# Unequal token parts in eight experts, earlier weighing of experts 7 and 8, and a second DMA queue at the end

### What does this kernel compute?

```python
x = x + selective_scan_layer(layernorm(x))        # 8 x 256 tokens, 128 channels
h = layernorm(x).reshape(2048, 128)
topk_probs, selected = top_k(softmax(h @ router_weight.T), 2)
# each of 8 experts keeps its 640 heaviest tokens; kept weights are normed
pre  = einsum('ech,edh->ecd', expert_inputs, ff_pre_act_weight)    # 8 x 640 x 128, 512 hidden
gate = einsum('ech,edh->ecd', expert_inputs, gate_weight)
expert_out = einsum('ecd,ehd->ech', pre * silu(gate), ff_post_act_weight)
out = x + zeros((2048, 128)).at[tokens].add(expert_out * kept_w)
```

### What was edited?

Expert 1's token parts become 256 and 384, the others' 384 and 256. In expert 1 VectorE's first token subtraction moves into the third expert's comparisons, and the fourth expert's table moves behind output tiles 3 and 4, with the row indices behind the token subtractions. Expert 7's first two output tiles go to another bank and are weighed ahead of expert 8's token copies, the other three right behind them. In expert 8 the first two tiles are weighed one unit sooner, and the third output tile no longer stands behind the wait for the last hidden unit. Two of the four last loads, and of the stores, are issued by ScalarE.

```diff
--- before.py
+++ after.py
@@ -39,6 +39,7 @@
 QUAD = 32
 PLANES = 3
 PIECES = 4
+EARLY_TILES = 2
 RANK = 64
 CH = 512
 NC = T // CH
@@ -59,8 +60,8 @@
 FC = DFF // P
 CAP = 640
 NQ = CAP // P
-QA = 3
-HALF = CAP // 2
+FIRST_TILES = (2,) + (3,) * (E - 1)
+WIDEST = 3 * P
 EPS_LN = 1e-05
 EPS_W = 1.1920929e-07
 NROUND = 8
@@ -221,7 +222,7 @@
         win_p = sb("win_p", [P, 2, 2, 2, DFF], F32R)
         xe_p = parts[:].rearrange("p s h k n -> p (s h k n)")[:, 0:4 * CAP].rearrange(
             "p (b i n) -> p b i n", b=2, i=2)
-        sg = later(2, HALF)
+        sg = later(2, WIDEST)
         hT = later(2, FC, CAP)
         ye = later(LEAD, NQ, D)
         zero = sb("zero", [P, D])
@@ -316,6 +317,7 @@
         s_in_high = sem("s_in_high")
         s_in_low = sem("s_in_low")
         s_down_tile = sem("s_down_tile")
+        s_first_down = sem("s_first_down")
         s_up = sem("s_up")
         s_silu = sem("s_silu")
         s_hidden = sem("s_hidden")
@@ -370,10 +372,21 @@
 
         xt_flat, xn_flat = (a[:].rearrange("p j d -> p (j d)") for a in (xt, xn))
         out_flat = out.rearrange("(p j) d -> p (j d)", p=P)
+        last_plane = planes[(PLANES - 1) * T:PLANES * T, :].rearrange("(p j) d -> p (j d)", p=P)
 
         def piece(a, k):
 
             return a[:, k * (T // PIECES):(k + 1) * (T // PIECES)]
+
+        def part_of(e, k):
+
+            a = FIRST_TILES[e] * P
+            return slice(0, a) if k == 0 else slice(a, CAP)
+
+        def down_place(e, q):
+
+            at = 7 if e == E - 2 and q < EARLY_TILES else 5 + q // 4
+            return psum[:, at, (q % 4) * P:(q % 4 + 1) * P]
 
         def landed(e):
 
@@ -475,10 +488,9 @@
                                   ).then_inc(s_plane_loaded[k], 16)
 
             sp.wait_ge(s_scattered[(E - 1) % LEAD], landed(E - 1))
-            last_plane = planes[(PLANES - 1) * T:PLANES * T, :].rearrange("(p j) d -> p (j d)", p=P)
-            for k in range(PIECES):
+            for k in range(0, PIECES, 2):
                 nc.sync.dma_start(piece(xn_flat, k), piece(last_plane, k)).then_inc(s_last_plane_loaded[k], 16)
-            for k in range(PIECES):
+            for k in range(0, PIECES, 2):
                 sp.wait_ge(s_summed_up, 3 + k)
                 nc.sync.dma_start(piece(out_flat, k), piece(bbc, k)).then_inc(s_result_stored, 16)
             sp.wait_ge(s_result_stored, 16 * PIECES)
@@ -811,9 +823,9 @@
             def tokens_low(e, b, parts_=(0, 1)):
 
                 for k in parts_:
-                    w, bk, o = ((QA * P, 4, 0), (CAP - QA * P, 6, QA * P))[k]
+                    cs = part_of(e, k)
                     dve.wait_ge(s_xe, 2 * e + k + 1)
-                    v.tensor_tensor(xe_p[:, b, 1, o:o + w], bank(bk, w), xe_p[:, b, 0, o:o + w].bitcast(F32),
+                    v.tensor_tensor(xe_p[:, b, 1, cs], bank(4 + 2 * k, cs.stop - cs.start), xe_p[:, b, 0, cs].bitcast(F32),
                                     ALU.subtract).then_inc(s_xe_low, 1)
 
             def weights_low(e, b, k):
@@ -837,22 +849,21 @@
                     dve.wait_ge(s_silu, e * (2 * FC) + (un + 1))
                     if un == 0 and e > 1:
                         dve.wait_ge(s_down, e - 1)
-                    v.tensor_tensor(hT[:, b, f, half * HALF:(half + 1) * HALF], psum[:, un % 2, 0:HALF],
-                                    sg[:, un % 2, :], ALU.mult).then_inc(s_hidden, 1)
+                    cs = part_of(e, half)
+                    w = cs.stop - cs.start
+                    v.tensor_tensor(hT[:, b, f, cs], psum[:, un % 2, 0:w], sg[:, un % 2, 0:w], ALU.mult).then_inc(s_hidden, 1)
                     if new < E:
                         for j in (range(un * NT // (2 * FC), (un + 1) * NT // (2 * FC)) if e else
                                   range((un - FC) * NT // FC, (un - FC + 1) * NT // FC) if un >= FC else ()):
                             one_hot(new, j)
                 if new < E:
                     columns(new)
-                if e == 0:
-                    gather_rows(new)
                 if e + 1 < E:
                     tokens_low(e + 1, 1 - b)
                     if e:
                         for k in range(2):
                             weights_low(e + 1, 1 - b, k)
-                if e and new < E:
+                if new < E:
                     gather_rows(new)
 
             ch.after()
@@ -866,8 +877,8 @@
                     ins = one_hot(e, j)
                     if e == 0:
                         ins.then_inc(s_first_one_hot, 1)
-                if e == LEAD - 1:
-                    tokens_low(0, 0, (0,))
+                    if e == LEAD - 1 and j == 8:
+                        tokens_low(0, 0, (0,))
                 if e:
                     columns(e)
                 if e < LEAD - 1:
@@ -1082,11 +1093,11 @@
 
             def spread_tokens(e, b, parts_=(0, 1)):
                 for k in parts_:
-                    w, bk, o = ((QA * P, 4, 0), (CAP - QA * P, 6, QA * P))[k]
+                    cs = part_of(e, k)
                     if k == 0 and e > 1:
                         act.wait_ge(s_up, (e - 1) * 2 * FC)
                     act.wait_ge(s_rows_turned, 2 * e + k + 1)
-                    a.activation(xe_p[:, b, 0, o:o + w], bank(bk, w), ACT.Copy).then_inc(s_xe, 1)
+                    a.activation(xe_p[:, b, 0, cs], bank(4 + 2 * k, cs.stop - cs.start), ACT.Copy).then_inc(s_xe, 1)
 
             def gates(e):
                 b, split, last = e % 2, 0 < e < E - 1, e == E - 1
@@ -1096,12 +1107,14 @@
                     act.wait_ge(s_up, g + 1)
                     if above_zero(g - 1):
                         act.wait_ge(s_hidden, g - 1)
-                    a.activation(sg[:, un % 2, :], psum[:, 2 + un % 2, 0:HALF], ACT.Silu).then_inc(s_silu, 1)
+                    cs = part_of(e, un // FC)
+                    w = cs.stop - cs.start
+                    a.activation(sg[:, un % 2, 0:w], psum[:, 2 + un % 2, 0:w], ACT.Silu).then_inc(s_silu, 1)
                     if e == 0 and un == FC - 1:
                         spread_tokens(0, 0, (1,))
-                    if e and un < NQ:
+                    if e and not last and un < NQ:
                         weigh(e - 1, un)
-                    if last and un == 2 * FC - 2:
+                    if last and un == 2 * FC - 3:
                         weigh_last(e, range(2))
                     if split and un >= 2 * FC - 2:
                         if un == 2 * FC - 2:
@@ -1112,11 +1125,13 @@
                 b = e % LEAD
                 if q == 0:
                     act.wait_ge(s_scatter_ids, 2 * e + 2)
-                    act.wait_ge(s_down, e + 1)
                     if e >= LEAD:
                         act.wait_ge(s_scattered[b], landed(e - LEAD))
-                a.activation(ye[:, b, q, :], psum[:, 5 + q // 4, (q % 4) * P:(q % 4 + 1) * P], ACT.Copy,
-                             scale=kw[:, b, q:q + 1]).then_inc(s_weighed, 1)
+                if e == E - 2 and q < EARLY_TILES:
+                    act.wait_ge(s_first_down, 1)
+                elif q in (0, EARLY_TILES):
+                    act.wait_ge(s_down, e + 1)
+                a.activation(ye[:, b, q, :], down_place(e, q), ACT.Copy, scale=kw[:, b, q:q + 1]).then_inc(s_weighed, 1)
 
             def weigh_last(e, tiles):
 
@@ -1132,9 +1147,22 @@
             spread_tokens(0, 0, (0,))
             for e in range(E):
                 gates(e)
+                if e == E - 2:
+                    for q in range(EARLY_TILES):
+                        weigh(e, q)
                 if e + 1 < E:
                     spread_tokens(e + 1, 1 - e % 2)
+                if e == E - 2:
+                    for q in range(EARLY_TILES, NQ):
+                        weigh(e, q)
             weigh_last(E - 1, range(2, NQ))
+
+            act.wait_ge(s_scattered[(E - 1) % LEAD], landed(E - 1))
+            for k in range(1, PIECES, 2):
+                nc.scalar.dma_start(piece(xn_flat, k), piece(last_plane, k)).then_inc(s_last_plane_loaded[k], 16)
+            for k in range(1, PIECES, 2):
+                act.wait_ge(s_summed_up, 3 + k)
+                nc.scalar.dma_start(piece(out_flat, k), piece(bbc, k)).then_inc(s_result_stored, 16)
 
 
         @blk.gpsimd
@@ -1543,16 +1571,18 @@
             def turn(e, tiles=range(NQ)):
 
                 b = e % LEAD
+                qa = FIRST_TILES[e]
                 for q in tiles:
-                    if e == 0 and q < QA:
+                    if e == 0 and q < qa:
                         keep_clock(WARM["gathered"])
                     pe.wait_ge(s_gathered[b][q], 16 * (e // LEAD) + 16)
                     if q == 0 and e:
                         pe.wait_ge(s_xe_low, 2 * e)
-                    if q == QA and e > 1:
+                    if q == qa and e > 1:
                         pe.wait_ge(s_weighed, NQ * (e - 1))
-                    ins = t.transpose(psum[:, 4 + 2 * (q // QA), (q % QA) * P:(q % QA + 1) * P], gx[:, b, q, :], ident)
```

(28 more changed lines are left out.)

### Where does the old version spend its time?

One profiled execution on the slowest core, in us unless ns is written; L12 is line 12 of the kernel. 1 busy time (PEld: TensorE's weight loads), 2 busy tenths in 40 slices (PEclk: granted clock), 3 DMA queues, 4 the chain that ended last, 5 costly groups with the idle time before them and its releaser, 6 DMA issues.

```text
span 285.8 us, 4443 instructions
## 1 busy us (share of the span) xinstructions
PE 239.8 (84%) x1467; PEld 165.1 (58%) x1467; DVE 232.2 (81%) x566; ACT 126.3 (44%) x270; POOL 194.1 (68%) x174
## 2 busy tenths in 40 slices
PE   6997979979996878797918988999999999999800
PEld 4642224315333323341715778899999999999700
DVE  3999999999999999998878877587878874555163
ACT  4585447727763655360220023364553736455300
POOL 2499998997799878897200477576777777744620
PEclk9999899987999999888977999999999999999965
DMA  7175380147014800110170022334242524310467
GB/s 208 52 175 195 73 213 8 33 111 224 2 22 105 243 0 0 37 37 0 39 256 2 22 55 48 87 119 141 65 156 57 160 72 145 88 37 22 136 256 268
DMA packets 23255, 28.37 MB, mean 99 GB/s; under 512 B 2816, under 2 KB 15296, under 8 KB 22848
## 3 DMA queue, kind: packets, MB, share of 16 engines
q1 hardware_dynamic: 20160, 22.64, 26.8%
q0 software_dynamic: 2560, 5.25, 6.8%
q10 hardware_dynamic: 512, 0.19, 0.3%
HBM read 14.97 MB, written 8.91 MB: 84 GB/s over the span
## 4 chain that ended last, share of the span: by engine, by line
PE 41%; DVE 29%; issue 12%; POOL 9%; DMA 4%; ACT 2%; SPq 0%; DVEq 0%; ACTq 0%; POOLq 0%
PE psum L1582 12%; DVE ring L561 10%; DVE ring L552 9%; PE psum L1561 6%; PE psum L1562 6%; PE psum L1563 6%; POOL ring L1224 4%; PE psum L1330 3%; DVE ring L778 2%; PE psum L1540 2%; POOL xn L1165 2%; PE psum L1396 2%; DMA wdt_s<-in_wdt 2%; DMA xn<-planes 1%; PE psum L1554 1%
## 5 line engine op out<-in xcount | busy, mean ns | idle before, releaser
L1224 POOL TENSOR_TENSOR ring<-ring,cbc 128x1024 f32<-128x1024 f32 x31 | 73.5, 2378 | 8.4 <-DVE ring L561 8.3
L561 DVE TENSOR_TENSOR_SCAN ring<-psum,ring 128x1024 f32<-128x1024 f32 x32 | 72.9, 2280 | 0.0
L1264 POOL DMA_INDIRECT ring<-rows,gid x40 | 38.4, 961 | 35.0 <-DVE gid L797 22.6
L982 ACT ACTIVATE psum<-psum,nega 128x510 f32<-128x510 f32 x64 | 39.5, 656 | 42.7 <-PE psum L1356 41.6
L1356 PE MATMUL psum<-stack,sel_r 128*128 128x512 f32 x116 | 47.2, 487 | 11.9 <-DVE ring L561 9.1
L1273 POOL DMA_INDIRECT planes<-ring,sid x40 | 40.3, 1008 | 19.3 <-issue 10.9
L840 DVE TENSOR_TENSOR ring<-psum,ring 128x320 f32<-128x320 f32 x64 | 31.4, 491 | 23.2 <-ACT ring L1099 18.4
L1356 PEld LDWEIGHTS psum<-stack,sel_r 128*128 128x128 f32 x116 | 20.1, 198 | 49.8 <-DVE ring L561 30.5
L1099 ACT ACTIVATE ring<-psum 128x320 f32<-128x320 f32 x64 | 28.1, 438 | 42.7 <-PE psum L1563 42.7
L1561 PE MATMUL psum<-parts,win_p 128*128 128x320 f32 x128 | 41.0, 320 | 2.0 <-DVE parts L816 2.0
L1396 PE MATMUL psum<-ring,cst 128*32 128x512 f32 x128 | 38.8, 665 | 3.2 <-POOL ring L1224 3.0
(11 more groups left out here) (174 smaller groups left out, 281.7 us busy)
## 6 DMA issues: line engine op xcount, KB each, us to landing
stack<-parts SPq DMA_DIRECT2D x16, 256.0 KB, 3.8
planes<-zero SPq DMA_DIRECT2D x3, 1024.0 KB, 6.8
win_s<-in_wg SPq DMA_DIRECT2D x8, 256.0 KB, 3.8
win_s<-in_w SPq DMA_DIRECT2D x8, 256.0 KB, 4.8
w_s<-in_w SPq DMA_DIRECT2D x8, 256.0 KB, 2.8
xt<-in_x SPq DMA_DIRECT2D x4, 256.0 KB, 4.5
out<-xt SPq DMA_DIRECT2D x4, 256.0 KB, 4.5
rows<-xn SPq DMA_DIRECT2D x4, 256.0 KB, 2.8
```

The costliest lines, as they stand in the source:

```text
L561: v.tensor_tensor_scan(hh[:, s].rearrange("p a b -> p (a b)"), decays(c, vv), uu[:, s].rearrange("p a b -> p (a b)"), 0.0, ALU.mult, ALU.a ...
L982: a.activation(at, at, ACT.Exp, scale=nega[:, g:g + 1]).then_inc(s_decay, 1)
L1224: g.tensor_tensor(hc[:, s], hh[:, s], cb, ALU.mult).then_inc(s_product, 1)
```

### How fast was the old version?

| what | value |
|---|---|
| time, median of three runs | 286.29 us (286.29 to 286.51) |
| profiled execution: its own time, span | 287.6 us, 285.8 us |
| mean granted TensorE clock | 0.936 |
| TensorE matmul busy (PE) | 239.8 us, 84% |
| VectorE busy (DVE) | 232.2 us, 81% |
| GpSimd busy (POOL) | 194.1 us, 68% |
| ScalarE busy (ACT) | 126.3 us, 44% |

### What was expected?

TensorE was taken to bound the kernel from expert 2 to expert 8, with scatters, last plane's load, sums and stores setting the end; -1.0 + 0.2 + 0.2 - 1.7 - 0.8 - 0.1 = -3.2 us gave 283.1 us, range 281.8 to 284.7.

### What happened to the run time?

The kernel now needs 0.82% more time.

With the change the kernel takes 288.69 us (median of 17 runs, 288.33 to 290.09), beside 286.39 us before (17 runs): a ratio of 1.0082 with a 95% interval from 1.0070 to 1.0093. The profiled execution has a span of 287.2 us and a mean granted clock of 0.944; from 164 to 272 us the clock is granted in full (1.00) in both traces, so it explains none of the difference in that stretch.

What follows compares the result with a forecast made beforehand.

Steps and rivals of the forecast that it cites:

- the bad case that was named: Strongest way to slower: VectorE last in every 256-wide half, expert 8 a microsecond late, 287.0 us; chance of slower 0.03.
- plus 0.2 us over all of experts 2 to 5: 256-wide halves: VectorE's product and two comparisons take slightly longer than the matmuls, +0.2 us.
- the 1.7 us that the forecast took off here: Expert 8's scatters: GpSimd has nothing left of expert 7, so the last scatter starts at 271.2, not 272.93, -1.7 us.
- The start: Expert 1: smaller first part keeps about 0.6 us, moving the table removes TensorE's 0.49 us wait; together about -1.0 us.
- the gathers' 1.28 us: Ahead of expert 1: gathers follow each other at 1.28 us; ScalarE's token copy comes forward by about that.
- Expert 7's early weighing: Before expert 8: VectorE's weight pass shifts by about 0.4 us, TensorE starts expert 8 about 0.2 us late, +0.2 us.
- The landing and the last pieces: End: without overlapping plane loads the last scatter's landing shrinks from 3.58 to about 2.8 us, -0.8; second queue -0.1 us.

### Why was the prediction wrong?

The forecast was 283.1 us, faster by 3.2 us; the kernel became slower by 2.3 us. Two steps failed, each by about 3 us, and both are terms that stood in the sum with a small number or with the other sign: units of 384 tokens (wide) ahead of units of 256 (narrow) made the way to expert 8 3.0 us longer, and sums that now ran beside expert 8's scatters cost 3.2 us. The outcome lies above even the bad case that was named, 287.0 us, for VectorE last in every 256-wide half and expert 8 a full microsecond late.

**Main cause, first half: the switch from wide to narrow units stalls TensorE in every expert.** The forecast said that units of 384 and 256 tokens cost TensorE the same as two of 320, plus 0.2 us over all of experts 2 to 5. The matmuls do cost the same: they follow each other at 0.177, 0.119 and 0.147 us. What was not worked out is how far TensorE may run ahead. The timeline of the changed kernel at the switch in expert 8 (start us, us, engine, line, operation):

```profile
263.00 0.34 PE L1593 MATMUL psum<-parts,win_p 128*128 128x384 f32 x1
...
263.17 0.28 PE L1591 MATMUL psum<-parts,win_p 128*128 128x256 f32 x1
...
263.37 0.49 ACT L1112 ACTIVATE ring<-psum 128x384 f32<-128x384 f32 x1 [0.57 <-PE psum L1593]
...
263.90 1.06 DVE L854 TENSOR_TENSOR ring<-psum,ring 128x384 f32<-128x384 f32 x2 [0.50 <-ACT ring L1112]
...
264.51 0.39 PE L1591 MATMUL psum<-parts,win_p 128*128 128x256 f32 x1
```

The value half of a unit writes into the bank that the product of the unit before last has to read first. So the way from a unit's last matmul over silu and product must be shorter than one unit and a gate half. With 320 tokens the way takes 1.15 us (in the trace before, expert 8's first unit is issued by 258.89 us and its product ends at 260.04) and TensorE has 1.5 x 0.885 = 1.33 us of work for that time. With 384 it is 1.29 us for 1.59 us of work. At the switch the wide unit's way of 1.29 us stands against the narrow units' 1.5 x 0.72 = 1.08 us: the last wide unit is issued by 263.17 us and its product ends at 264.46; the value half of the second narrow unit, which would have started at 263.17 + 1.08 = 264.25 us, starts at 264.51, right behind that product. In expert 7 the four narrow units behind the wide ones take 3.35 us (250.24 to 253.59), where their 24 matmuls need 2.86. Each expert's period grew by 0.46 to 0.50 us, from the second expert's first unit to the eighth's by 3.0 us. With the halves put back to 320 tokens and all else of the change left in, but for the place of expert 8's third output tile, the periods were as before (12.63 us from expert 2 to expert 3, 12.22 from 6 to 7), and the time 285.79 instead of 288.69 us. With 256 tokens ahead of 384 in every expert the periods were only 0.24 and 0.10 us longer than with equal halves, so that most of the loss is the order and not the narrow units as such. VectorE's comparisons, which the forecast named as the danger in this place, are not the cause: expert 7's period, with none of them in it, grew by 0.50 us too. The wait does end on a product of VectorE, as the named bad case had it, but on that of the last wide unit.

**Main cause, second half: sums that start earlier hold up GpSimd's scatters.** The forecast had the first two planes loaded sooner, and took from that only that the last scatter would land faster. But the sums of those planes start when the loads land, at 269.80 and 272.41 us, and now stand beside the scatters of expert 8. Scatters that began under a sum took 3.03 and 2.30 us instead of 0.97 and ended 0.85 us behind the sum's end; the last one started at 275.85 us where the forecast had 271.2. (A part of that is the first half's: expert 8's first output tile came at 265.13 us instead of 263.49, and the first scatter at 267.26 us where 265.2 was forecast.) Before the change no scatter began under a sum, as the first one started 0.22 us behind the last scatter:

```profile
272.93 0.97 POOL L1273 DMA_INDIRECT planes<-ring,sid  x1 [0.30 <-issue]
273.15 2.29 DVE L881 TENSOR_TENSOR bbc<-bbc,xt 128x2048 f32<-128x2048 f32 x1 [4.93 <-DMA bbc<-planes]
```

That trace held a sign of the danger all the same: a scatter that began at 245.01 us, under VectorE's weight pass (244.32 to 245.60 us), took 1.44 us and ended 0.85 us behind the pass. With the sums held back behind the last scatter, and all else of the change left in, every scatter of expert 8 took 0.97 us, and the kernel took 285.48 instead of 288.69 us. The traffic of the earlier plane loads is not the cause: the loads were as early there. The way from expert 8's first unit to the last scatter's start was then 13.65 us, where it is 15.03 before the change and 17.02 with it, so that most of the 1.7 us that the forecast took off here was there to be had. With both causes taken away, by equal halves and held sums, it took 283.61 us, near the forecast.

**The start.** Forecast -1.0 us for expert 1's smaller first part and for the table behind two output tiles; the traces show -1.13 us up to expert 2's first unit. The reason for the loss against the gathers' 1.28 us was the forecast one as well: the first products wait for columns and scatter indices, and TensorE for them (0.49 us).

**Expert 7's early weighing.** Forecast: VectorE's weight pass slips and TensorE starts expert 8 0.2 us late. So it was: expert 8's first unit starts 2.92 us behind expert 7's third output tile (255.91 to 258.83 us), where it was 2.71 us before (255.19 to 257.90), 0.06 us behind the end of the weight pass in both. That is far from the full microsecond that the forecast named as part of its bad case.

**The landing and the last pieces.** The last scatter's landing shrank from 3.58 to 2.25 us, more than the 0.8 us forecast. That the plane loads no longer overlap it fits, as the second plane's load was in flight until about 276.1 us before; no run changes this alone. The sum that stood beside it before is not the reason: in the kernel whose sums waited for a semaphore of GpSimd's queue a sum ran beside the last scatter's landing again (273.84 to 276.13 us), and it came 1.29 us behind the scatter's end, as with the change (1.28 us) and not as before (2.61 us). Two queues made the stretch from the last loads to the end 0.2 us shorter, against 0.1 forecast: the loads are issued in 0.84 us instead of 1.74, but VectorE's first last sum starts 3.63 us behind them instead of 3.23.

### What carries over to other kernels?

Before making the pieces of a pipeline unequal, compare at the change of size the round trip of the larger piece with the work that the smaller pieces give the engine that runs ahead: equal totals say nothing about it. And when work off the critical path is moved earlier, list what its consumers will then run beside; a sum that had slack held up a scatter that had none, and holding the sums behind the last scatter gave back 3.2 us.

### What did the runs show of the hardware?

A GpSimd indirect scatter that starts while VectorE runs a `tensor_tensor` with both inputs in SBUF (128x2048 float32, 2.29 us) does not end until 0.84 to 0.85 us after that operation's end; this held in all seven cases seen, in five kernels (lengths of 1.49 to 3.03 us). A scatter that had started 0.22 us or more ahead of the sum (five cases, up to 0.63 us) took 0.96 to 0.97 us as without it, and the sum took 2.29 us in every case.

The Trainium skill, page "SBUF — State Buffer", section "Who interferes with whom", says that a VectorE instruction with two SBUF inputs contends with a GpSimd instruction that reads SBUF, and that the order of issue decides which of the two is blocked. Where the sum came first the trace agrees, with 3.03 us beside 0.97 us; where the scatter came first the sum took its 2.29 us all the same. The same section infers that a `tensor_tensor` does not stall DMAs, since descriptor generation needs the write interface and not the read one. These indirect scatters are held up on GpSimd, and the measurement decides; which part of their work is held up, no run shows.

Where the sums waited for a semaphore that GpSimd's queue raised behind its last scatter, it went up before that scatter's instruction started: the sum that it released began 0.64 us ahead of it (271.44 and 272.08 us). Where a small fill on GpSimd behind the scatter raised it, the fill started 0.96 us behind the scatter's start (272.39 and 273.35 us), so that its semaphore came when the instruction was over.
